# Routing stage of a mixture-of-experts kernel: weight splitting moved off the routing, sigmoids of all logits, gathers issued ahead of scatters

**Trace summary.** One profiled execution on the slowest core, in us unless ns is written; L12 is line 12 of the kernel. 1 busy time (PEld: TensorE's weight loads), 2 busy tenths in 40 slices (PEclk: granted clock), 3 DMA queues, 4 the chain that ended last, 5 costly groups with the idle time before them and its releaser, 6 DMA issues.

```text
span 405.2 us, 6411 instructions
## 1 busy us (share of the span) xinstructions
PE 331.8 (82%) x1627; PEld 215.8 (53%) x1627; DVE 216.3 (53%) x449; ACT 175.5 (43%) x370; POOL 214.7 (53%) x198
## 2 busy tenths in 40 slices
PE   3868999999999640268888898979989899999882
PEld 1325766767676420236555565655656556566550
DVE  1747888989886879603433443334433244444241
ACT  2566766666666340014433343434334333434330
POOL 0688997767664529130444535544355544535533
PEclk9968999999999955559999999999999999999998
DMA  7956786565536240140545555446554555555535
GB/s 197 316 174 181 235 258 197 195 197 194 199 140 183 105 129 0 32 107 0 99 66 100 106 104 97 69 100 105 106 101 72 103 98 101 106 104 86 97 57 78
DMA packets 29762, 50.60 MB, mean 125 GB/s; under 512 B 5472, under 2 KB 9312, under 8 KB 29728
## 3 DMA queue, kind: packets, MB, share of 16 engines
q0 software_dynamic: 9008, 21.66, 29.4%
q1 hardware_dynamic: 19232, 27.99, 21.5%
q10 hardware_dynamic: 1488, 0.54, 0.6%
HBM read 30.45 MB, written 19.73 MB: 124 GB/s over the span
## 4 chain that ended last, share of the span: by engine, by line
DMA 21%; PE 19%; issue 17%; POOL 17%; DVE 11%; ACT 7%; POOLq 2%; DVEq 2%; ACTq 2%
DMA xg<-xn_rows,jgather 11%; DMA out_rows<-y,jscatter 8%; POOL gu_lo L347 6%; PE bank L888 4%; PE bank L893 3%; PE bank L896 3%; POOL rstd L324 3%; POOL dn_lo L347 2%; DVEq L806 2%; DVE OB L762 2%; POOLq L418 2%; PE bank L921 2%; POOL out_rows L431 2%; PE bank L999 2%; DVE y L816 2%
## 5 line engine op out<-in xcount | busy, mean ns | idle before, releaser
L431 POOL DMA_INDIRECT out_rows<-y,jscatter x39 | 62.0, 1590 | 114.2 <-DVE y L816 52.7
L807 DVE SCALAR_TENSOR_TENSOR h<-bank,xg,h 128x256 f32<-128x256 f32 x39 | 18.9, 484 | 109.5 <-ACT h L567 69.6
L896 PE MATMUL bank<-gu_hi,x_lo 128*128 (+1 forms) x220 | 70.7, 443 | 0.0
L888 PE MATMUL bank<-gu_hi,x_hi 128*128 (+1 forms) x220 | 65.4, 420 | 2.7 <-ACT x_hi L492 2.4
L921 PE MATMUL bank<-dn_hi,h_lo 128*128 (+1 forms) x110 | 45.5, 495 | 18.0 <-DVE h_lo L645 18.0
L347 POOL TENSOR_TENSOR gu_lo<-stage,gu_hi 128x1024 bf16<-128x1024 f32 x18 | 44.2, 2457 | 27.7 <-ACT gu_hi L479 27.6
L893 PE MATMUL bank<-gu_lo,x_bf 128*128 (+1 forms) x220 | 58.4, 389 | 0.0
L412 POOL DMA_INDIRECT xg<-xn_rows,jgather x39 | 41.5, 1065 | 19.8 <-issue 11.6
L567 ACT ACTIVATE h<-bank,xg 128x256 f32<-128x256 f32 x39 | 18.5, 474 | 73.1 <-PE bank L896 73.1
L888 PEld LDWEIGHTS bank<-gu_hi,x_hi 128*128 128x128 f32 x220 | 39.7, 193 | 18.4 <-issue 11.4
L896 PEld LDWEIGHTS bank<-gu_hi,x_lo 128*128 128x128 f32 x220 | 42.0, 191 | 13.1 <-issue 0.6
(11 more groups left out here) (127 smaller groups left out, 491.9 us busy)
## 6 DMA issues: line engine op xcount, KB each, us to landing
stage<-in_L_ffn_gate_up_w SPq DMA_DIRECT2D x16, 512.0 KB, 3.9
xin<-in_x SPq DMA_DIRECT2D x16, 256.0 KB, 4.3
xn_rows<-xn SPq DMA_DIRECT2D x16, 256.0 KB, 3.9
stage<-in_L_ffn_down_w SPq DMA_DIRECT2D x8, 512.0 KB, 3.7
out_rows<-x SPq DMA_DIRECT2D x16, 256.0 KB, 4.3
out_rows<-zeros POOLq DMA_DIRECT2D x1, 1024.0 KB, 5.0
ctx_in<-in_ctx SPq DMA_DIRECT2D x1, 768.0 KB, 8.7
xg<-xn_rows,jgather POOLq DMA_INDIRECT x39, 4.2
```

The source lines that it names most:

```text
L431: g.indirect_dma_start(out=out, out_offset=bass.IndirectOffsetOnAxis(ap=jscatter[:, n - TILES:n - TILES + 1], axis=0), in_=y[:, r, :], in_ ...
L888: tn.matmul(ps_g(n)[:], x_hi[:, n % TS, k, :], gu_hi[:, e, k, :], start=(k == 0), stop=False)
L896: last = tn.matmul(ps_g(n)[:], x_lo[:, n % TS, k, :], gu_hi[:, e, k, :], start=False, stop=(k == KC - 1))
```

**Starting point.**

- time, median of 3: 408.21 us
- profiled execution: time, span: 406.97 us, 405.2 us
- busy: TensorE, VectorE, ScalarE, GpSimd: 331.8, 216.3, 175.5, 214.7 us
- stretch 0 to 130 us: TensorE busy, granted clock: 116.05 us, 0.96
- stretch 130 to 175 us: TensorE busy, granted clock: 16.66 us, 0.65
- stretch 175 to 405 us: TensorE busy: 199.13 us

**Reference program.**

```python
x = x + xattn(ctx, ctx, mask, kpad, layernorm(x), Wq, bq, Wk, bk)
xn = layernorm(x).reshape(-1, 512)
shared = silu(xn @ shared_gate_w) * (xn @ shared_up_w) @ shared_down_w
logits = xn @ router_w                        # (2048, 8)
top_val, top_idx = top_k(logits, 2)
probs = zeros_like(logits); probs[t, top_idx[t]] = sigmoid(top_val[t])
xin = probs.T[:, :, None] * xn[None]
gate, up = split(einsum('etd,edf->etf', xin, gate_up_w), 2)
expert_out = einsum('eti,eid->etd', silu(gate) * up, down_w)
x = x + shared + expert_out.sum(0)
```

**Patch.**

- Weight chunks: 21 early chunks are spread over tiles 0 to 14 (two each in the first six tiles, none in tile 15), where they went up to tile 15. Of the last six, three low parts stay where they were and three are made on GpSimd after the first four gathers. TensorE then waits only for the chunks of the expert of each of the first four routed jobs, by a table `jlow`.
- `R` (one-hot times tile number) is built by 16 small ScalarE multiplications, where one GpSimd operation did it. `OB` is built by 32 VectorE operations that compare 128 row numbers with a scalar per partition, where 4 compared 1024 numbers with a broadcast operand.
- Probabilities: ScalarE takes exp(-logit) of all 8 logits tile by tile, and VectorE makes the sigmoids of all of them, right after the choice; before, it was done for the chosen two, late.
- Order: the rank product on TensorE goes ahead of the down product of shared job 14; VectorE makes the routing tables ahead of its work for shared job 15; `table_s` is set after `jgather`, and `jscatter` has its own semaphore.
- In the loop of routed jobs, GpSimd issues the gather of job n + 4 ahead of the scatter of job n.

The diff, without buffer placements and names of semaphores:

```diff
--- before.py
+++ after.py
@@ -235,7 +236,7 @@
             return pair[0][:, place, CH * i:CH * (i + 1), :] if i < 2 else pair[1][:, place]
 
         def chunks(s):
-            return range(2 * s, 2 * s + 2) if s < 5 else range(s + 5, s + 6)
+            return range(2 * s, 2 * s + 2) if s < 6 else range(s + 6, s + 7) if s < TILES - 1 else range(0)
 
         def stored_xn(t):
             return 16 * (t // XS + 1)
...
@@ -289,12 +290,12 @@
                 for c in chunks(s)[1:]:
                     weights(c + 3)
                 xn_store(s)
-            y_store(TILES - 3)
             for c in range(EARLY + 3, CHUNKS):
                 weights(c)
-            y_store(TILES - 2)
+            y_store(TILES - 3)
             sp.wait_ge(p8_s, 1)
             sp.dma_start(xn_dram.rearrange("(t p) d -> p t d", p=P)[:, :, D:ROW], p8[:]).then_inc(st_p8, 16)
+            y_store(TILES - 2)
             y_store(TILES - 1)
 
         @block.gpsimd
...
@@ -371,7 +372,6 @@
                     iota(iotap[:], [[1, P]], 0, 0)
                 if s == 5:
                     iota(jcol[:], [[1, ROUTED]], 0, 0)
-                    iota(t128[:], [[0, K], [P, TILES]], 0, 0)
                     iota(tok1[:], [[0, 1]], 1, 1)
                 if s == 6:
                     iota(turns16[:], [[16, (ROUTED + 1) // XS], [0, XS]], 0, 0)
...
@@ -394,13 +394,7 @@
                     pool.wait_ge(max_s, TILES)
                 low_part(c)
 
-            for c in range(EARLY, EARLY + 4):
-                late_low(c)
-            pool.wait_ge(G_s, 1)
-            g.tensor_tensor(R[:, :, 1, :], G[:],
-                            t128[:].rearrange("p k t -> p (k t)").unsqueeze(2).to_broadcast([P, NC, ROUTED]),
-                            ALU.mult).then_inc(R0_s, 1)
-            for c in range(EARLY + 4, CHUNKS):
+            for c in range(EARLY, EARLY + 3):
                 late_low(c)
 
             def gather(n):
...
@@ -437,13 +431,17 @@
             pool.wait_ge(st_p8, 16)
             for n in range(TILES, TILES + XS):
                 gather(n)
+            for c in range(EARLY + 3, CHUNKS):
+                late_low(c)
             for t in range(TILES - X2S, TILES):
                 pool.wait_ge(st_y[t % X2S], stored_y(t))
             pool.wait_ge(st_trash, 16)
+            pool.wait_ge(scatter_s, 1)
+            pool.wait_ge(need_s, XS - 1)
             for n in range(TILES, JOBS):
-                scatter(n)
                 if n + XS < JOBS:
                     gather(n + XS)
+                scatter(n)
             for n in range(JOBS - XS, JOBS):
                 pool.wait_ge(add_y[n % XS], 16 * ((n - TILES) // XS + 1))
 
...
@@ -499,6 +497,10 @@
                 bank_ = ps_hT[:, 0:I].rearrange("p (c t) -> p c t", c=IC)
                 a.copy(h_hi[:, n % 2], bank_).then_inc(hhi_s, 1)
                 a.copy(h_bf[:, n % 2], bank_).then_inc(hbf_s, 1)
+
+            def chosen_exp(t):
+                act.wait_ge(logit_ps, t + 1)
+                a.activation(pexp[:, t, :], ps_logit[:, E * t:E * (t + 1)], ACT.Exp, scale=-1.0).then_inc(pexp_s, 1)
 
             def normal(s):
                 act.wait_ge(nmr_s, s + 1)
...
@@ -534,6 +536,7 @@
                     x_high(s - 1)
                 if j >= 0:
                     h_high(j)
+                    chosen_exp(j)
                 normal(s)
 
             def late_high(c):
...
@@ -546,15 +549,20 @@
             half_tanh(TILES - 2)
             x_high(TILES - 1)
             h_high(TILES - 2)
+            chosen_exp(TILES - 2)
             late_high(EARLY)
+            act.wait_ge(lg2_s, 1)
+            chosen_exp(TILES - 1)
             half_tanh(TILES - 1)
             late_high(EARLY + 1)
             late_high(EARLY + 2)
-            act.wait_ge(top_s, 1)
-            a.activation(pexp[:], top[:], ACT.Exp, scale=-1.0).then_inc(pexp_s, 1)
-            h_high(TILES - 1)
             act.wait_ge(c_half, 1)
             a.activation(spent[:], mhalf[:, 0:1], ACT.Silu)
+            act.wait_ge(G_s, 1)
+            for t in range(TILES):
+                last = a.mul(R[:].rearrange("p (k t) m j -> p k t m j", k=K)[:, :, t, 1, :],
+                             G[:].rearrange("p (k t) j -> p k t j", k=K)[:, :, t, :], float(P * t))
+            last.then_inc(R0_s, 1)
             for c in range(EARLY + 3, CHUNKS):
                 late_high(c)
             act.wait_ge(map_ps, 4)
...
@@ -567,8 +575,9 @@
                 a.activation(h[:, n % 2, :], ps_g(n)[:, 0:I], ACT.Silu,
                              scale=xg[:, n % XS, bass.ds(e + (D - 1), 1)]).then_inc(act_s, 1)
 
+            h_high(TILES - 1)
+            x_high(TILES)
             act.wait_ge(expert_s, 1)
-            x_high(TILES)
             for n in range(TILES, JOBS):
                 if n > TILES:
                     h_high(n - 1)
...
@@ -680,12 +689,17 @@
                     x_mean(s + AHEAD)
                 inv_sum(s)
                 residual(s)
+                if s == TILES - 1:
+                    x2_stats(s)
+                    x2_mean(s)
                 if j >= 0:
                     gated_shared(j)
-                x2_stats(s)
+                if s < TILES - 1:
+                    x2_stats(s)
                 if j >= 1:
                     y_shared(j - 1)
-                x2_mean(s)
+                if s < TILES - 1:
+                    x2_mean(s)
                 if s >= 1:
                     x_low(s - 1)
 
...
@@ -702,6 +716,7 @@
             def choose():
                 dve.wait_ge(c_table, 1)
                 dve.wait_ge(logit_ps, TILES)
+                dve.wait_ge(pexp_s, TILES - 1)
                 for t in (TILES - X2S, TILES - X2S + 1):
                     dve.wait_ge(st_y[t % X2S], stored_y(t))
                 v.memset(ohs[:, 0:E], 0.0)
...
@@ -717,19 +732,15 @@
                     then(v.tensor_reduce(best[:], eq[:], X, ALU.max))
                     then(v.tensor_tensor(chosen, ids, wide(best[:], [P, TILES, E]), ALU.is_equal))
                     if k == 0:
-                        then(v.scalar_tensor_tensor(lg2[:], chosen, -BIG, lg, ALU.mult, ALU.add))
+                        v.scalar_tensor_tensor(lg2[:], chosen, -BIG, lg, ALU.mult, ALU.add).then_inc(lg2_s, 1)
+                        dve.wait_ge(lg2_s, 1)
                         src = lg2[:]
                 v.tensor_tensor(ohs[:, E:(TILES + 1) * E], oh[:, 0], oh[:, 1], ALU.add).then_inc(ohs_s, 1)
-                v.tensor_scalar(top[:], top[:], -88.0, BIG, ALU.max, ALU.min).then_inc(top_s, 1)
 
             def weights_of_choices():
-                dve.wait_ge(pexp_s, 1)
-                then(v.tensor_scalar(prob[:], pexp[:], 1.0, None, ALU.add))
-                then(v.reciprocal(prob[:], prob[:]))
-                then(v.tensor_tensor(both[:].rearrange("p k (t e) -> p (k t) e", e=E),
-                                     oh[:].rearrange("p k (t e) -> p (k t) e", e=E),
-                                     wide(prob[:].rearrange("p k t -> p (k t)"), [P, NC, E]), ALU.mult))
-                v.tensor_tensor(p8[:].rearrange("p t e -> p (t e)"), both[:, 0], both[:, 1], ALU.add).then_inc(p8_s, 1)
+                dve.wait_ge(pexp_s, TILES)
+                then(v.tensor_scalar(p8[:], pexp[:], BIG, 1.0, ALU.min, ALU.add))
+                v.reciprocal(p8[:], p8[:]).then_inc(p8_s, 1)
 
             def count():
                 dve.wait_ge(rank_ps, 1)
...
@@ -748,6 +759,7 @@
                     then(v.tensor_reduce(slot[:], both2[:].rearrange("p k (t e) -> p (k t) e", e=E), X, ALU.add))
                 v.tensor_scalar(job[:], slot[:], 7, None, ALU.logical_shift_right)
                 then(v.tensor_scalar(row[:], slot[:], P - 1, None, ALU.bitwise_and))
+                v.tensor_copy(rowf[:], row[:]).then_inc(row_s, 1)
 
             def job_of_choice():
                 v.tensor_tensor(G[:], wide(job[:], [P, NC, ROUTED]), jcol[:].unsqueeze(1).to_broadcast([P, NC, ROUTED]),
...
@@ -759,47 +771,54 @@
                 n = NC // 4
                 if part >= 2:
                     dve.wait_ge(map_ps, part - 1)
-                v.tensor_tensor(OB[part % 2][:], iotap[:].unsqueeze(1).to_broadcast([P, n, P]),
-                                wide(row[:, part * n:(part + 1) * n], [P, n, P]), ALU.is_equal).then_inc(OB_s, 1)
+                dve.wait_ge(row_s, 1)
+                for i in range(n):
+                    last = v.tensor_scalar(OB[part % 2][:, i, :], iotap[:], rowf[:, part * n + i:part * n + i + 1], None,
+                                           ALU.is_equal)
+                last.then_inc(OB_s, 1)
 
             def job_experts():
                 then(v.tensor_tensor(ecmp[:], wide(jcol[:], [P, ROUTED, E]),
                                      ntile[3][:, 4:].unsqueeze(1).to_broadcast([P, ROUTED, E]), ALU.is_ge))
                 then(v.tensor_reduce(efl[:], ecmp[:], X, ALU.add))
-                v.tensor_scalar(jexpert[:], efl[:], float(E - 1), 1.0, ALU.min, ALU.add).then_inc(expert_s, 1)
```

(57 more changed lines are left out.)

**Predicted.** Two stretches were taken to set the end where the change acts: the routing and the routed jobs. Savings of 10 us and 18 us sum to 28 us, giving about 380 us, range 371 to 392.

**Outcome.** Faster: a run takes 6.7% less time than it did.

The changed kernel takes 381.25 us (median of 4 runs, 380.86 to 381.78) against 407.85 us before (median of 4); the ratio is 0.9328, 95% interval 0.9288 to 0.9369. That is 26.6 us less, with 380 us forecast. The profiled execution took 381.52 us, its span is 379.8 us, 25.4 us shorter than before.

The account below looks back on a forecast made before the run.

Parts of the forecast that it names:

- The loop: Routed jobs: each gather issued one job earlier, behind the scatter of job n - 1, removes TensorE's waits; 18 us saved.
- the strongest doubt: Routed jobs: scatters land later, the four y buffers run out, routing's gain is lost; about 410 us, chance of slower 0.02.
- Lists of row numbers ahead of other work: Routing, map's copy to first gather: making the tables first cuts 4.9 us to about 1.5, saving 3.4 us.
- the shorter way from the job numbers to the copied map: Routing: GpSimd's low parts and multiplication moved away, R built faster, OB in small pieces; about 7 us shorter.
- Ranks ahead of the down product: Routing, TensorE's order: the rank product goes ahead of the down product; about 1.5 us saved.
- The last shared job behind the tables: Routing's end: last shared job runs behind the tables, its down product before TensorE's first transpose; about 2 us lost.
- The routing as a whole: Net of the routing's gains and losses, up to the first transpose of gathered rows: about 10 us saved.

**Why the prediction was right, and which of its steps missed.**

The kernel became 26.6 us faster (407.85 to 381.25 us) and the forecast was 28 us. The main cause is one swapped pair of lines: GpSimd, which issues in program order, now issues the gather of job n + 4 (the DMA that fetches its rows) ahead of the scatter of job n (the DMA that adds its result to the output). That alone, in the kernel before, gave 387.22 us, 0.9482 of the time; the change without it gave 400.44 us, 0.9823.

**The loop, forecast at 18 us: right, 17.9 us.** Before, a gather had to wait on GpSimd until the scatter ahead of it had its result, so it was issued 4.2 us ahead of its transpose, which is as long as a gather takes (4.2 us from issue to landing). Any late scatter stopped TensorE: 18.8 us in 20 jobs. One job earlier, the distance is 8.6 us, and TensorE waits 0.6 us in all. The size could be read from the waits of TensorE alone: with only the order changed, the loop took 211.3 us instead of 230.2, and the 18.8 us less are all of these waits.

**The scatters were the strongest doubt: they do not hold TensorE, but they come close once.** The first scatters each wait for the one before to land, and start 5.6 to 7.0 us apart (at 184.43, 190.21, 195.85, 201.61, 207.45 and 214.45 us), while jobs come every 5.0 us. The lag eats the slack of the gathers, and job 27 waits 0.6 us. After that, a scatter need not wait for one of the same expert just ahead, and they catch up: those at 223.32 and 226.58 us lie 3.3 us apart.

**Lists of row numbers ahead of other work, forecast at 3.4 us, and the shorter way from the job numbers to the copied map, at 7 us: right, 3.2 and 7.5 us.** Most of the second is taken from waiting: VectorE's first half of the row tables took 6.57 us while GpSimd subtracted weights (to get their low parts) beside it, and the same two instructions, put back into the changed kernel, took 2.35 us with GpSimd idle. With the last three subtractions moved back beside the routing, other VectorE operations stretched from 0.42 to 2.58 us and from 0.57 to 3.33 us, the way from the choice to the first gather grew by 4.9 us and the kernel took 386.55 us. The Trainium skill, "SBUF — State Buffer", section "SBUF: two separate sides", says why: VectorE and GpSimd share a pair of SBUF ports. VectorE needs it for an operation in a two-port performance mode, or for one with two SBUF inputs when the GpSimd operation reads SBUF, and whichever starts first keeps the pair for its whole instruction while the other waits. The trace agrees: the operation that adds two SBUF tensors took 2.43 us at 143.84 us beside a subtraction that ended at 146.12 us, and at 146.19 us the one that reads one operand from PSUM took its usual 0.41 us beside the next subtraction. Operations with one SBUF tensor as input were held too: VectorE's part of the table `R` took 2.52 us beside a subtraction before and 0.55 us without one after. No run here shows in which mode they ran.

**Ranks ahead of the down product, forecast at 1.5 us: this step missed, it brought 0.4 us.** From the start of VectorE's choice of experts to the start of the counting, 13.18 us became 10.52, which is 2.7 us less. But 2.3 us of it lie in the choice itself (9.57 us, then 7.31), for which the prediction had no gain: before, three of its operations ended with a subtraction on GpSimd, and now two do. Behind the choice 3.61 us became 3.21. TensorE did have the ranks sooner, 1.04 us behind the choice instead of 3.57, but VectorE now makes the sigmoids of all logits first, and starts counting 2.2 us after the ranks are there. The first operation of the sigmoids took 2.05 us and ended with the third subtraction. The prediction gave that move no price, and no run put the sigmoids back behind the counting.

**The last shared job behind the tables, forecast at 2 us lost: 1.2 us.** From the first gather to the first transpose, 3.58 us became 4.82.

**The routing as a whole, forecast at 10 us: 7.5 us; here a step is missing.** From the start of the choice to the first transpose the routing got 12.1 us shorter, more than forecast, but the choice began 4.6 us later, and nothing ahead of it stood in the sum. That the total came so close is in part luck: the shorter choice, without a term of its own, gave back half of what the later start cost. Three things made it start late. The largest, 2.5 us in the two traces, is the new order of VectorE at tile 15, the last: statistics ahead of the gated product of shared job 13, so that TensorE waits 1.48 us instead of 0.56, and its granted clock falls from 1.00 to a mean of 0.66, between its levels of 2.4 and 1.2 GHz, in the 5 us behind. With the old order the wait was 0.57 us, the clock stayed at 1.00, tile 15 followed tile 14 in 5.26 us instead of 7.79 and the kernel took 377.41 us. Another 1.1 us is the last logits, which wait 0.8 us for an exponential on ScalarE and stand behind a transpose; no run changed that alone. Most of the last 0.95 us goes back to tile 5, which makes two low parts since the change, where it made one: the step from the transposes of tile 6 to those of tile 7 is 7.5 us in the changed kernel and in all runs that keep its schedule of chunks, and 6.7 us in the kernel before and in the run with only the gathers moved. That schedule was not tried by itself.

**A small loss within the gain.** TensorE now waits for all weights anew in every routed job from the fifth on. That raises the distance of jobs from 4.96 to 5.02 us; with the wait made once, it was 4.96 us again, and that kernel took 379.28 us. The loop of the changed kernel is 0.9 us longer than with the order alone; how much of that is this wait is open.

**What to carry to other kernels.**

On an engine that issues in program order, put the request that feeds the pipeline ahead of the one that empties it: compare the distance from a load's issue to its use with the load's own length, and if they are equal, every late store stops the consumer. Where a VectorE operation has a mean far above that of the same shape elsewhere, look at what GpSimd does beside it before changing its form. And when work is moved out of one stage, price the stage that it is moved into, and what a longer wait there does to TensorE's clock.

**What the runs showed of the hardware.**

- A wait of 1.48 us of TensorE at the end of the shared pipeline went with a drop of the granted clock from 1.00 to 0.66 over the next 5 us; at 0.57 us in the same place it stayed at 1.00. In the changed kernel and the four experiments with the longer wait (1.47 to 1.50 us) tile 15 follows tile 14 in 7.8 to 9.0 us; in the kernel before and the two with the shorter one, in 5.25 to 5.26 us.
- A semaphore wait that is long since met is not free in TensorE's stream: one more in each job raised the wait ahead of a weight load from 0.37 to 0.43 us and the period of a job by 0.06 us.
- 16 VectorE comparisons of 128 bf16 numbers with a scalar per partition took 2.69 us, two of 1024 with a broadcast operand 2.35 us.
